# One block of two attentions and four feed-forwards: a norm moved into the attention before it, routing by groups of 512 tokens, the last expert by tiles

**Trace summary.** One profiled execution on the slowest core, in us unless ns is written; L12 is line 12 of the kernel. 1 busy time (PEld: TensorE's weight loads), 2 busy tenths in 40 slices (PEclk: granted clock), 3 DMA queues, 4 the chain that ended last, 5 costly groups with the idle time before them and its releaser, 6 DMA issues. The chain is left out here.

```text
span 1758.0 us, 31967 instructions
## 1 busy us (share of the span) xinstructions
PE 1481.0 (84%) x10794; PEld 1108.5 (63%) x10794; DVE 1204.5 (69%) x4788; ACT 1071.2 (61%) x2593; POOL 792.2 (45%) x1104
## 2 busy tenths in 40 slices
PE   6869999999999999987740994799999999981795
PEld 5746677676767676756630894466666666651795
DVE  6648777777777777647651573688999999971452
ACT  5757667766676767634420341588888888870341
POOL 3435555555544555431545355111444454235365
PEclk9979999999999999998965897699999999995898
DMA  3900000000000000000102453000000000001352
GB/s 117 231 4 1 1 2 1 1 1 1 1 1 1 2 1 1 1 1 26 58 29 54 100 108 50 20 1 7 14 8 19 20 13 5 11 11 44 94 110 29
DMA packets 75938, 52.89 MB, mean 30 GB/s; under 512 B 6712, under 2 KB 69946, under 8 KB 75776
## 3 DMA queue, kind: packets, MB, share of 16 engines
q1 hardware_dynamic: 58784, 39.44, 8.0%
q0 software_dynamic: 15616, 10.23, 4.1%
q10 hardware_dynamic: 1376, 1.18, 0.2%
HBM read 28.25 MB, written 26.26 MB: 31 GB/s over the span
## 5 line engine op out<-in xcount | busy, mean ns | idle before, releaser
L783 POOL TENSOR_TENSOR a0prob<-a0prob,a0inv 128x512 f32<-128x512 f32 (+3 forms) x512 | 349.8, 720 | 325.0 <-DVE a0inv L989 325.0
L933 ACT ACTIVATE a0prob<-a0prob,a0nm 128x512 f32<-128x512 f32 (+3 forms) x512 | 281.7, 554 | 35.2 <-DVE a0nm L982 35.0
L1478 ACT ACTIVATE a1prob<-a1prob,a1nm 128x384 f32<-128x384 f32 (+3 forms) x512 | 252.2, 553 | 7.0 <-DVE a1nm L1585 5.7
L1585 DVE CUSTOM_DVE_ANT_0 a1prob<-a1ps,a1bias 128x256 f32<-128x256 f32 (+3 forms) x512 | 228.6, 485 | 14.5 <-issue 14.3
L982 DVE CUSTOM_DVE_ANT_0 a0prob<-a0ps,a0bias 128x512 f32<-128x512 f32 (+3 forms) x512 | 231.2, 482 | 1.2 <-issue 1.2
L1304 PE MATMUL a1pt<-ident,a1prob 128*128 128x128 f32 x1280 | 197.9, 285 | 31.4 <-DVE a1PT L1594 21.0
L1304 PEld LDWEIGHTS a1pt<-ident,a1prob 128*128 128x128 f32 x1280 | 145.6, 144 | 73.1 <-DVE a1PT L1594 37.2
L827 PE MATMUL a0pt<-ident,a0prob 128*128 128x128 f32 x1280 | 181.6, 281 | 5.1 <-POOL a0prob L783 4.4
L827 PEld LDWEIGHTS a0pt<-ident,a0prob 128*128 128x128 f32 x1280 | 141.6, 142 | 48.8 <-POOL a0prob L783 18.2
L835 PE MATMUL a0pm<-a0PT,a0V 128*64 128x512 f32 (+3 forms) x1024 | 157.7, 444 | 0.0
L995 DVE COPY a0PT<-a0pt 128x256 f32<-128x256 f32 (+1 forms) x256 | 136.8, 554 | 16.9 <-PE a0pt L827 16.9
(11 more groups left out here) (398 smaller groups left out, 3474.9 us busy)
## 6 DMA issues: line engine op xcount, KB each, us to landing
m1w<-in_W SPq DMA_DIRECT2D x24, 256.0 KB, 3.5
m2w<-in_W SPq DMA_DIRECT2D x24, 256.0 KB, 3.7
slots<-blank SPq DMA_DIRECT2D x16, 330.0 KB, 7.2
m1in<-slots SPq DMA_DIRECT2D x8, 330.0 KB, 3.2
m2in<-slots SPq DMA_DIRECT2D x8, 330.0 KB, 3.7
skew<-a0rows SPq DMA_DIRECT2D x1, 2056.0 KB, 9.1
a0bias<-skew SPq DMA_DIRECT2D x1, 2048.0 KB, 8.3
summed<-x SPq DMA_DIRECT2D x8, 256.0 KB, 2.3
```

The costliest lines, as they stand in the source:

```text
L783: c = nc.gpsimd.tensor_tensor(s, s, inv[n % 2][a][:, i:i + 1].broadcast_to([P, (i + 1) * P]), ALU.mult)
L933: nc.scalar.activation(s, s, ACT.Exp, bias=negmax[n % 2][a][:, i:i + 1], scale=-1.0, accum_out=total[n % 2][a][:, i:i + 1]).then_inc(exp_o ...
L1478: nc.scalar.activation(s, s, ACT.Exp, bias=negmax[n % 2][a][:, i:i + 1], scale=-1.0).then_inc(exp_ok, 1)
L1585: nc.vector.tensor_tensor_reduce(out=prob[n % 2][a][:, START[i]:START[i] + w], in0=bank[:, at:at + w], in1=bias[:, n % G4 * G4 + a, S - w: ...
```

**Starting point.**

| | us |
|---|---|
| median of 3 runs | 1758.3 (1752.63 to 1759.89) |
| the profiled execution's own time | 1760.05 |
| its span | 1758.0 |
| TensorE busy | 1481.0 (84%) |
| VectorE busy | 1204.5 (69%) |
| ScalarE busy | 1071.2 (61%) |
| GpSimd busy | 792.2 (45%) |
| mean granted TensorE clock | 0.922 |

**Task.**

```python
x = x + 0.5 * ffn0(ln(x))        # silu(x Wg^T) * (x Wu^T), times Wd^T; hidden 384, int weights / 127
x = x + attn0(ln(x))             # 16 heads of 64, causal, bias by clipped distance, projection Wp
x = x + 0.5 * ffn0(ln(x))
x = x + 0.5 * moe(ln(x))         # 8 experts, the best 2, hidden 512, capacity 640 rows an expert
x = x + attn1(ln(x))             # 16 heads of 8, causal, linear bias by head
x = x + 0.5 * moe(ln(x))

def moe(xt):
    gate_logits = xt @ Wg + bg
    top_v, top_i = top_k(gate_logits, 2)
    label = one_hot(top_i, E).sum(axis=1)
    seq = cumsum(label, axis=0) * label          # place of a token in its expert's queue
    valid = (seq > 0) & (seq <= capacity)
    # rows go to slot expert * capacity + seq - 1; the expert runs on its slots;
    # its rows come back weighted by softmax(top_v)
```

**Modification.**

1. The norm ahead of the second feed-forward is made inside the first attention for seven of the eight sequences: statistics on VectorE as rows of x are done, scales and rows on GpSimd, four transposes on TensorE through the bank pm, then ScalarE and VectorE make XTh and XTl. The eighth is made in the feed-forward.
2. The first routing goes by single groups (before: three single groups, two pairs and a single one). GpSimd's order is now fixed: three tiles of group g are sent, then the power (the reciprocal root) of group g + 3, then the last tile. The addresses take 7 VectorE operations a piece instead of 12.
3. The loads of x for the second attention are issued at the end of the experts' block, behind the last adds, instead of at the start of the attention's block.
4. The last expert's second product goes into five banks, tile by tile, and each tile is weighted and added as it is done.
5. The second router's weights come from Tanh instead of Exp and a reciprocal.

```diff
 def second_ffn(tag, router, ahead):
     @block.gpsimd
-        for q in range(3):
-            before.power(pool, q)
+        ahead.power(pool, B - 1)
         router.constants(pool)
-        before.power(pool, 3)
-        router.power(pool, 0)
...
-        router.send(pool, 0)
-        router.send(pool, 1, 0, 2)
-        router.power(pool, 3)
-        router.send(pool, 1, 2, 4)
...
+        for g in range(3):
+            router.power(pool, g)
+        for g in range(GROUPS - 1):
+            router.send(pool, g, 0, 3)
+            if g + 3 < GROUPS:
+                router.power(pool, g + 3)
+            router.send(pool, g, 3, 4)
     @block.tensor
-            pe.wait_ge(before.lo_ok, g + 1)
+            pe.wait_ge(ahead.lo_ok, B - 1 if g < B - 1 else B)
...
-        turned, scored, ranked = ended(s - 1), ended(s - 2), ended(s - 3)
+        turned, scored, ranked = group(s - 1), group(s - 2), group(s - 3)
 def wide_attention(tag, d, consts, ahead):
+    def turned_ahead(n):
+        if n == STEPS:
+            return B - 2
+        if n >= 2 * PAIRS and n % PAIRS == PAIRS - 3:
+            return n // PAIRS - 2
+        return None
     @block.gpsimd     # behind the normalisation of step n
+        b, k = n // PAIRS, n % PAIRS
+        if b >= 1 and k == PAIRS - 2:
+            ahead.scales(pool, b - 1)
+        if b >= 1 and k == PAIRS - 1:
+            ahead.rows(pool, nc.gpsimd, b - 1, 0, 2)
+        if b >= 2 and k == 0:
+            ahead.rows(pool, nc.gpsimd, b - 2, 2, 4)
     @block.tensor
+        if turned_ahead(n - 1) is not None:
+            pe.wait_ge(ahead.lo_ok, turned_ahead(n - 1) + 1)
         project(n + 1, 0)
...
+        if turned_ahead(n) is not None:
+            pe.wait_ge(vc_ok, units(n))
+            ahead.turn(pe, turned_ahead(n), pm)
     @block.scalar
         exponential(n, 2, 1)
+        if turned_ahead(n) is not None:
+            ahead.high(act, turned_ahead(n), pm)
     @block.vector
         maximum(n, 1, 1)
+        if turned_ahead(n) is not None:
+            ahead.low(dve, turned_ahead(n), pm)
+        if closing(n):
+            dve.wait_ge(x_ok, QT * (n // PAIRS - 1) + n % PAIRS)
+            ahead.one(n // PAIRS - 1, n % PAIRS - 1)
+        if n >= PAIRS and n % PAIRS == QT + 1 and n < STEPS:
+            ahead.close(dve, n // PAIRS - 1)
 def narrow_constants(...):
+    def fetch(sp, sums):
+        rows = sums[0:TOKENS, :].rearrange("(t p) c -> p t c", p=P)
+        for b in range(B):
+            sp.dma_start(x[:, 4 * b:4 * b + 4, :], rows[:, 4 * b:4 * b + 4, :]).then_inc(x_in[b], 16)
 def router(...):
-    nc.scalar.activation(ex[:, tiles(b)], s1[:, tiles(b)], ACT.Exp).then_inc(e_ok, 1)
+    nc.scalar.activation(lean[:, tiles(b)], s1[:, tiles(b)], ACT.Tanh, scale=-0.5).then_inc(e_ok, 1)
 def experts(...):
     @block.gpsimd
         for j in range(ST):
+            if e == E - 1 and j > 0:
+                pool.wait_ge(res_ok, e + j + 1)
     @block.sync
+        if beside is not None:
+            sp.wait_ge(added, 16 * ST * E)
+            beside.fetch(sp, sums)
     @block.tensor
+        def down_last(e, p):
+            pe.wait_ge(hid_ok, UNITS * (e + 1))
+            pe.wait_ge(res_ok, e)
+            for j in range(ST):
+                for c in range(HC1):
+                    d = nc.tensor.matmul(alone[j], hid[:, c, j * P:(j + 1) * P], w3[p][:, c, :],
+                                         start=(c == 0), stop=(c == HC1 - 1))
+                d.then_inc(down_ok, 1)
```

More of the change, by code:

```diff
@@ L428, in second_ffn, with group @@
                 steps = range(GROUPS + 3)
[L430 to L436, removed]
+                def group(g):
+                    return g if 0 <= g < GROUPS else None
                 with nc.Block() as block:
@@ L506, in _ @@
                                 down(s - 1)
-                            if 1 <= s < GROUPS - 1:
-                                before.turn(pe, s + 1)
+                            if s == 1:
+                                ahead.turn(pe, B - 1, tp)
                             if scored is not None:
-                                router.logits(pe, router.first(scored), pl)
-                                if router.last(scored) > router.first(scored):
-                                    router.turn(pe, router.last(scored), pr)
+                                router.logits(pe, scored, pl)
                             if s < GROUPS:
                                 up(s, 1)
-                            if scored is not None and router.last(scored) > router.first(scored):
-                                router.logits(pe, router.last(scored), pl)
                             if ranked is not None:
@@ L522, in _ @@
                             if turned is not None:
-                                router.turn(pe, router.first(turned), pr)
+                                router.turn(pe, turned, pr)
                     @block.scalar
@@ L537, in silu @@
                             nc.scalar.activation(gate[:, b, :], pg[b][:], ACT.Silu).then_inc(silu_ok, 1)
[L539 to L542, removed]
                         for s in steps:
-                            turned, scored, ranked = ended(s - 1), ended(s - 2), ended(s - 3)
+                            turned, scored, ranked = group(s - 1), group(s - 2), group(s - 3)
                             if s < GROUPS:
                                 silu(s, 0)
[L547 to L550, removed]
+                            if s == 1:
+                                ahead.high(act, B - 1, tp)
                             if s < GROUPS:
@@ L555, in _ @@
                             if turned is not None:
-                                router.normalise(act, router.first(turned))
+                                router.normalise(act, turned)
                             if s < GROUPS:
@@ L559, in _ @@
                             if turned is not None:
[L560 to L564, removed]
+                                router.take(act, turned, pr)
                     @block.vector
                     def _(dve):
-                        def read(q):
-                            before.stats(dve, CUTS[q], CUTS[q + 1])
-                            before.start(dve, q)
                         def gated(g, c):
@@ L586, in add @@
                             router.stats(dve, 4 * g, 4 * g + 4)
[L587 to L592, removed]
+                            router.start(dve, g)
+                        ahead.stats(dve, B - 1)
                         dve.wait_ge(w_in, 48)
                         nc.vector.tensor_scalar(wf[:], wi[:], float(np.float32(1.0 / 127.0)), None, ALU.mult).then_inc(w_ok, 1)
-                        before.newton(dve, 1)
                         dve.wait_ge(w_ok, 1)
@@ L599, in _ @@
                         nc.vector.tensor_tensor(wl[:], wf[:, 0:2, :], wh[:].bitcast(F), ALU.subtract).then_inc(w_ok, 1)
-                        before.low(dve, 0)
-                        before.low(dve, 1)
-                        read(2)
                         for s in steps:
-                            turned, scored, ranked = ended(s - 1), ended(s - 2), ended(s - 3)
+                            turned, scored, ranked = group(s - 1), group(s - 2), group(s - 3)
                             if s < GROUPS:
@@ L608, in _ @@
                                 add(s - 1)
[L609 to L612, removed]
+                            if s == 1:
+                                ahead.low(dve, B - 1, tp)
                             if s < GROUPS:
@@ L616, in _ @@
                                 router.newton(dve, turned)
-                            if scored is not None and router.last(scored) == router.first(scored):
+                            if scored is not None:
                                 router.choose_first(dve, scored, pl)
-                            if s in (0, 2, 4):
-                                before.newton(dve, s // 2 + 2)
+                            if s == 0:
+                                ahead.newton(dve, nc.vector, B - 1)
+                                ahead.rows(dve, nc.vector, B - 1, 0, 4)
                             if s < GROUPS:
@@ L623, in _ @@
                             if scored is not None:
[L624 to L627, removed]
+                                router.choose_second(dve, scored)
                             if ranked is not None:
                                 router.address(dve, ranked)
-                            if s in (0, 2):
-                                read(s // 2 + 3)
         def wide_constants(ctx, tag, d, scale, q_w, k_w, v_w, p_w, p_bias, relative):
@@ L785, in _ @@
                                 c.then_inc(norm_ok, 1)
+                            b, k = n // PAIRS, n % PAIRS
[5 more added lines that the diff above has]
+                                ahead.rows(pool, nc.gpsimd, b - 2, 2, 4)
+                        ahead.rows(pool, nc.gpsimd, B - 2, 2, 4)
                     @block.tensor
```

(119 more changed lines are left out.)

63 lines of the change are left out of this document (18 added, 45 removed).

**Predicted.** TensorE was taken to bound the first attention, GpSimd's transfers the second feed-forward's path. Sum: 1758.3 + 7.5 + 0 + 3 - 1.5 - 2.5 = 1764.8; 1763 us was said, range 1743 to 1776.

**After the run.** Run time stayed within half a per cent, up by 0.2%.

The changed kernel took 1761.12 us, median of 15 runs (1758.74 to 1764.57); the kernel before took 1757.72 us in the same session (15 runs, 1750.70 to 1762.01). The ratio is 1.002, with a 95% interval from 1.0011 to 1.0028: slower, by 3.4 us.

A forecast was written before the change was run, and what follows sets the result against it.

The forecast's parts named there:

- the transfers: Second feed-forward, GpSimd's transfers: starts some 3 us earlier, but about 16 us for each of five groups; last transfer unchanged: 0.
- the first attention: First attention, TensorE-bound: four transposes (0.60 us) and a 0.5 us stall on bank pm, seven times: plus 7.5 us.
- the weights and addresses: Shorter weights and addresses: minus 2.5 us.
- the loads of x: Before the second attention: eight loads issued inside the experts' block come earlier but hold back its end: plus 3 us.
- what would turn the result: Second feed-forward: if GpSimd streams without waiting for VectorE, transfers end some 24 us earlier; time about 1740 us.
- Last expert by tiles: Last experts by tiles still wait for the adds before them: minus 1.5 us for both.

**Why the prediction was right, and where it was not.**

The forecast was 1763 us, 5 us slower than before; 1761.12 us was measured, 3.4 us slower. It named the right way, and its main term, the transfers, came out by the mechanism that it gave. Of its other terms, the first attention was put too high, the weights and addresses saved less than was said, and the loads of x cost nothing where 3 us were forecast. The closeness is partly luck: its terms add up to 1764.8 us, 6.5 more than before, and 1763 was said instead without a reason, while the stretches that the terms stand for grew by 2.8 us.

**The main cause.** The change gains little and loses a little because the second feed-forward doesn't get shorter. Its path runs through GpSimd's indirect transfers to the experts' slots, and in the new order the reciprocal root for a later group stands behind six of them. VectorE waits for that root 23.5 us in five waits, GpSimd then waits 27.6 us for VectorE's addresses, and the groups are locked at 16.7 us each, of which GpSimd's eight transfers and one root fill 10.9 us and its wait 5.8. From first to last the transfers take 118.6 us, before 115.7. Only the root's place was moved in two further kernels: behind two transfers the kernel took 1737.34 us and 12.1 us a group, behind eight 1772.87 us and 19.3 us a group. So the 2.8 us that the feed-forward wins at its head, where no norm stands ahead of its first product any more, are lost again in the transfers, and what remains is the price in the first attention, 5.7 us in this profile and 3.9 to 5.8 in the four profiles with the same attention, less some small gains.

**Transfers: right.** The prediction said that the last transfer would end where it did, because a loop of about 16 us a group (six transfers of 1.28 us, the root, then on VectorE a Newton step for the root, both choices of an expert and the addresses, 6.7 us) eats the earlier start. Measured from the end of the first attention, the last transfer came 0.5 us later than before, and the loop was 16.7 us. In it VectorE's part was longer than was put down, 8.3 us from the end of the root to the next group's first transfer (859.72 to 868.00 us), not 6.7. The prediction read one wait of VectorE for a root in the kernel before, 3.51 us; there was a second and longer one, so the old order had such waits too, two of them, 16.7 us in all:

```profile
912.54 0.16 DVE L127 TENSOR_TENSOR m1nt<-m1nrs 128x4 f32<-128x4 f32 x1 [13.18 <-POOL m1nrs L121]
```

The prediction also named what would turn the result: if GpSimd streamed without waiting for VectorE, the transfers would end some 24 us earlier and the time be about 1740 us. With the root moved behind the first tile, that is nearly the case: GpSimd's waits for addresses fall to 4.0 us, the transfers take 21.9 us less, and the kernel took 1737.34 us.

**First attention: right in kind, too large.** The prediction put 1.1 us on each of seven sequences, 7.5 us: 0.6 for four transposes on an engine that has no gap, and 0.5 for a stall of the next projection, which shares their bank. The trace shows the stall, but not its cost. The step with a turn took 10.86 us instead of 9.71, and the one behind it 8.99 instead of 9.52: 0.62 us net, the transposes alone. That holds for the first five turns; the sixth cost 0.4 us. The turn of the last step cost 2.1 us in this profile: TensorE waited 0.71 us for a row of GpSimd's, and then ran at the lower granted clock, 1.09 us for the transposes and 4.54 for the 16 products behind them. The sum is 5.7 us. In the two kernels that differ only in the root's place there was no such wait, the products took 3.0 and 3.1 us, and the last turn cost 0.6 and 0.7 us. Taking the turns away, and leaving the statistics and rows in, gave the attention its old length (584.27 us against 584.41), so room on GpSimd and VectorE was read rightly, but for the row that the last turn waits for.

**Start of the second attention: wrong.** The prediction said that the loads of x, 5.7 us to issue, would hold back the end of the experts' block and cost 3 us. This is the step that failed. The block's end was held back, but by less than half of that. Before, 5.1 us passed between the end of GpSimd's last operation (the mask of the bias) and the next block. With the loads inside, the next block began 1.3 us after the last of them; from the end of the mask to the block's start it took 6.4 us, 1.2 more than with the loads put back (5.1). Against that the first norm started 1.0 us into the block instead of 2.8. From the last expert's first add to that norm it took 0.7 us less than before, not 3 more, and with the loads put back 0.5 us more again. The runs are too coarse for this: with the loads put back alone the kernel took 1759.62 us, from 0.9997 to 1.0025 of the kernel before.

**Last expert by tiles: right.** Minus 1.5 us for both layers was forecast, no more, because the first add still waits for the adds of the expert before it; no working was given for the size. The time between the first adds of the last two experts went from 12.14 to 11.53 us and from 12.43 to 11.56: minus 1.5 us, although the first tile's result was ready 4.1 us before its add started (1078.44 + 0.35 to 1082.92 in the trace). This is read from one profile of each kernel; no run tried it alone.

**Weights and addresses: too large.** Minus 2.5 us was forecast for the second router's weights and the shorter addresses, without a working. The end of the second router, from ScalarE's last copy of O to the last group's first transfer, shrank by 1.3 us; the 32 rounds of the second attention took 438.3 us from the first to the last copy of O, before 438.7. In those rounds a few instructions fewer on VectorE bought nothing that can be read. The first router's shorter addresses lie inside the loop of 16.7 us, and what they saved there is not known; no run tried any of this alone. Tanh in place of Exp cost no further table load: the second attention has one in both kernels, here that of the kernel after (from the costliest-groups view of ScalarE: line, operation, count, busy us, mean ns, idle before).

```profile
L1463 ACT ACT_TABLE_LOAD x1 | 1.3, 1283 | 0.0
```

By this the trace agrees with the Trainium skill, ScalarE: Activation LUTs, section Table sets: the hidden batching unit, which lists tanh in the set of exp.

**What to carry to other kernels.**

When an in-order queue carries both bulk transfers and a short operation that another engine needs for the next round, follow the loop around: what stood ahead of the short operation set the period here, and one line moved by two tiles was worth 24 us here, more than all that the change had rearranged. Look in the waits view for two engines that wait for each other the same number of times (here five times each, 23.5 and 27.6 us). Work moved into a stage that one engine bounds cost that engine's share of it here, 0.62 us a turn for 0.63 us of transposes: a short stall was made good in the next step. The last turn, with no step behind it, cost from 0.6 to 2.1 us from one profile to the next.

**What the runs showed of the hardware that was not expected.**

GpSimd took 29.9 us and VectorE 8.2 us more work in 500 us of the first attention with no loss that can be read, although both read and write on-chip tiles: this is the kernel with the statistics and rows in and the transposes, copies and subtractions out, and its attention took 584.27 us against 584.41. GpSimd's products of the softmax took 722 ns each in it, and 720 before.

TensorE's granted clock was lower after TensorE had waited. In one round of the changed kernel's transfers it stood idle for 5.3 us, up to 879.14 us. The clock was 1.00 from 872 to 874 us, 0.50, the lower of its two levels (1.2 of 2.4 GHz), from 880 to 884, and 1.00 again from 886 to 888; products of one form took 0.40 us ahead of the pause and 0.63 behind it. Over the transfers of the first seven groups TensorE was busy for 49.01 of 102.70 us and the mean clock was 0.70; with the root behind the first tile it was busy for 45.56 of 80.80 us, and the mean was 0.77. Two lines of the windows view, the changed kernel and then that one:

```profile
851.00:953.70 102.70, 49.01 (x250) 42.73 (x248) 49.63 (x249) 19.57 (x50) 60.31 (x61) 0.70 0.12 37
```

```profile
847.20:928.00 80.80, 45.56 (x264) 40.04 (x262) 49.77 (x249) 19.57 (x50) 60.24 (x61) 0.77 0.16 47
```
